# A gated cross-attention block in which the residual add leaves VectorE for ScalarE and GpSimd, with row-tiled mask matmuls and a packed key tile

## What was changed

The residual, one VectorE instruction for each tile that read the attention from PSUM, scaled it and added it to `xres`, becomes two: ScalarE copies the PSUM bank, scaled, into a new tile `attn` as its first work of a slot, and GpSimd adds `attn` to `xres` as its first. VectorE's second layer norm statistics move behind four MATCH_REPLACE8 of the slot. GpSimd's list is put in another order: the inverse deviation of the second layer norm comes ahead of the first's, and both come ahead of `new_state`, which used to open the even slot; `old_part_of` moves ahead of the `neg` add. On TensorE the three mask matmuls contract over 32 rows each, at different partitions, where they contracted over 128; the low part of the first gate is put behind the transposes; and two waits are for `attn_in` where they were for `x2_in`. The keys of a batch lie in 10 head columns, in which upper and lower partitions hold different heads, where they lay in 16. Declarations and changed counts are left out.

```diff
...
 HB = 6
-SCORE_TILES = ((0, P, 1, 2, 4, 2, 0), (0, 64, 0, 0, 4, 0, 0), (64, P, 0, 4, 4, 1, 0), (0, 64, 1, 0, 2, 0, 4), (64, P, 1, 6, 2, 1, 4))
+KW = 10
+KEY_COLS = ((0, 4), (4, KW))
+SCORE_TILES = ((0, P, 1, 6, 4, 2, 0), (0, 64, 0, 0, 4, 0, 0), (64, P, 0, 0, 4, 1, 0), (0, 64, 1, 4, 2, 0, 4), (64, P, 1, 4, 2, 1, 4))
+ROW_TILE = 32
 HEAD_RUNS = ((0, 4, 0), (4, 2, 8), (6, 4, 4), (10, 2, 14), (12, 4, 10))
...
 FIRST_HEADS = 12
+BEFORE_STATS = 4
 PART = (2, 2, 0, 1)
...
             pool.wait_ge(row_set, 1)
-            nc.gpsimd.memset(first_row[0:1], 1.0).then_inc(row_set, 1)
+            for a in range(3):
+                nc.gpsimd.memset(first_row[ROW_TILE * a:ROW_TILE * a + 1], 1.0).then_inc(row_set, 1)
+            pool.wait_ge(row_set, 4)
             pool.wait_ge(pool_set, 4)
...
             pool.wait_ge(pool_set, 9)
+            nc.gpsimd.tensor_tensor(kmask[:, 0:4], cmask[:, 0:4], cmask[:, 4:8], ALU.add).then_inc(pool_set, 1)
+            nc.gpsimd.tensor_tensor(kmask[:, 4:6], cmask[:, 0:2], cmask[:, 6:8], ALU.add).then_inc(pool_set, 1)
+            nc.gpsimd.tensor_copy(kmask[:, 6:KW], cmask[:, 2:6]).then_inc(pool_set, 1)
             for c in range(KC):
...
+            def residual(s):
+                at_least(pool, biased, s + 1)
+                at_least(pool, attn_in, s + 1)
+                nc.gpsimd.tensor_tensor(xres[:, s], xres[:, s], attn[:], ALU.add).then_inc(x2_in, 1)
             def slot(i, u):
                 t = 2 * i + u
-                k = i - 3
-                if u == 0 and there(k, IT):
-                    new_state(k)
+                if there(t - 2):
+                    residual(t - 2)
                 if u == 0 and there(i - 2, IT):
                     at_least(pool, gate_ps, 4 * (i - 2))
                     hold(pool, held, yT_in, i - 1)
                     nc.gpsimd.tensor_tensor(yTl[:], yT[:], yTh[:].bitcast(F32), ALU.subtract
                                             ).then_inc(yTl_in, 1)
+                if there(t - 2):
+                    inverse_deviation(t - 2, mv2, ve2, rs2, nm2, ln2_var, ln2_eps, rs2_in, rstd2, yhat_in)
                 if there(t + 4):
                     inverse_deviation(t + 4, mv1, ve1, rs1, nm1, ln1_var, ln1_eps, rs1_in, rstd1, xhat_in)
-                if there(t - 2):
-                    inverse_deviation(t - 2, mv2, ve2, rs2, nm2, ln2_var, ln2_eps, rs2_in, rstd2, yhat_in)
+                if u == 0 and there(i - 3, IT):
+                    new_state(i - 3)
+                if u == 1 and there(i - 2, IT):
+                    old_part_of(i - 2)
                 if there(t + 1):
...
                     state_low(i - 1)
-                if u == 1 and there(i - 2, IT):
-                    old_part_of(i - 2)
                 if u == 1 and slot_is(i, -1):
                     pool.wait_ge(keys_sb, KD)
                     for b in range(1, B):
                         for m in range(KD):
-                            nc.gpsimd.tensor_tensor(kbd[:, b, m], keysT[:, m, b:b + 1, :].broadcast_to([P, HC, NK]),
-                                                    cmask.rearrange("p (h o) -> p h o", o=1).broadcast_to([P, HC, NK]),
-                                                    ALU.mult).then_inc(kbd_set, 1)
+                            c0, c1 = KEY_COLS[m]
+                            nc.gpsimd.tensor_tensor(kbd[:, b, c0:c1],
+                                                    keysT[:, m, b:b + 1, :].broadcast_to([P, c1 - c0, NK]),
+                                                    kmask[:, c0:c1].rearrange("p (h o) -> p h o", o=1)
+                                                    .broadcast_to([P, c1 - c0, NK]), ALU.mult).then_inc(kbd_set, 1)
                 if u == 1 and slot_is(i, 0):
...
-                dve.wait_ge(pool_set, 9)
+                dve.wait_ge(pool_set, 12)
                 dve.wait_ge(keys_sb, KD)
                 for m in range(KD):
-                    nc.vector.tensor_tensor(kbd[:, 0, m], keysT[:, m, 0:1, :].broadcast_to([P, HC, NK]),
-                                            cmask.rearrange("p (h o) -> p h o", o=1).broadcast_to([P, HC, NK]),
-                                            ALU.mult).then_inc(kbd_set, 1)
+                    c0, c1 = KEY_COLS[m]
+                    nc.vector.tensor_tensor(kbd[:, 0, c0:c1], keysT[:, m, 0:1, :].broadcast_to([P, c1 - c0, NK]),
+                                            kmask[:, c0:c1].rearrange("p (h o) -> p h o", o=1)
+                                            .broadcast_to([P, c1 - c0, NK]), ALU.mult).then_inc(kbd_set, 1)
...
                     largest(top1, u, range(FIRST_HEADS))
-                if there(t - 2):
-                    s = t - 2
-                    at_least(dve, biased, s + 1)
-                    at_least(dve, attn_ps, s + 1)
-                    nc.vector.scalar_tensor_tensor(xres[:, bass.ds(s, 1), :],
-                                                   o_ps[:, D:2 * D].rearrange("p (o d) -> p o d", o=1),
-                                                   tg[:, 0:1], xres[:, bass.ds(s, 1), :], ALU.mult, ALU.add
-                                                   ).then_inc(x2_in, 1)
                 if there(t):
                     largest(top1, u, range(FIRST_HEADS, H)).then_inc(top1_in, 1)
+                if there(t):
+                    hold(dve, held, top1_in, t + 1)
+                    take_out(neg, top1, u, range(BEFORE_STATS))
                 if there(t - 2):
                     s = t - 2
                     hold(dve, held, x2_in, s + 1)
                     hold(dve, held, rstd2, s)
                     nc.vector.bn_stats(st2[:], xres[:, bass.ds(s, 1), :]).then_inc(ln2_stat, 1)
                 if there(t):
-                    hold(dve, held, top1_in, t + 1)
-                    take_out(neg, top1, u, range(H - FIRST_HEADS))
+                    take_out(neg, top1, u, range(BEFORE_STATS, BEFORE_STATS + 3))
                 if there(t - 2):
                     hold(dve, held, ln2_stat, t - 1)
                     nc.vector.bn_aggr(mv2[:], st2[:]).then_inc(ln2_var, 1)
                 if there(t):
-                    take_out(neg, top1, u, range(H - FIRST_HEADS, H)).then_inc(left_in, 1)
+                    take_out(neg, top1, u, range(BEFORE_STATS + 3, H)).then_inc(left_in, 1)
                 if u == 1 and slot_is(i, -1):
...
                 k = i - 2
+                if there(t - 2):
+                    s = t - 2
+                    at_least(act, x2_in, s)
+                    at_least(act, attn_ps, s + 1)
+                    nc.scalar.activation(attn[:], o_ps[:, D:2 * D], ACT.Copy, scale=tg[:, 0:1]).then_inc(attn_in, 1)
                 if there(t - 1):
                     s, v = t - 1, 1 - u
                     at_least(act, kept_in, s + 1)
                     nc.scalar.activation(kept[:, v], kept[:, v], ACT.Abs).then_inc(mag_in, 1)
-                if u == 0 and there(k - 1, IT):
-                    at_least(act, wfl_in, 8)
-                    gate(k - 1, 3)
                 if u == 0 and there(k, IT):
                     at_least(act, gate_ps, 4 * k)
                     at_least(act, yT_ps, k + 1)
                     nc.scalar.activation(yTh[:].rearrange("p k u n -> p (k u n)"), pt_ps[0][:], ACT.Copy)
                     nc.scalar.activation(yT[:].rearrange("p k u n -> p (k u n)"), pt_ps[0][:], ACT.Copy
                                          ).then_inc(yT_in, 1)
+                if u == 0 and there(k - 1, IT):
+                    at_least(act, wfl_in, 8)
+                    gate(k - 1, 3)
                 if u == 1 and there(t + 3):
...
                     products(dst, of_state(k, g, m) + of_input(g, m, with_high), stop=False)
-                    if g == 0 and m == 0:
-                        at_least(pe, yTl_in, k + 1)
                     done = products(dst, of_input(g, m, with_low), start=False)
                 if chunks[-1] == KD - 1:
                     done.then_inc(gate_ps, 1)
+            def first_gate_high(k):
+                products(gate_bank(k, 0)[:, 0:2 * P], of_state(k, 0, 0) + of_input(0, 0, with_high), stop=False)
+            def first_gate_low(k):
+                at_least(pe, yTl_in, k + 1)
+                products(gate_bank(k, 0)[:, 0:2 * P], of_input(0, 0, with_low), start=False)
...
                 elif j == 1:
-                    pe.wait_ge(x2_in, T)
+                    pe.wait_ge(attn_in, T)
                 else:
...
                     n = min(HB, H - HB * a)
-                    mm(s_ps[:, a, 0:n * NK], first_row[:],
-                       mbias[:, bass.ds((i + 1) // IB, 1), :].broadcast_to([P, n, NK]), start=True, stop=True)
+                    r = slice(ROW_TILE * a, ROW_TILE * (a + 1))
+                    mm(s_ps[:, a, 0:n * NK], first_row[r],
+                       mbias[r, bass.ds((i + 1) // IB, 1), :].broadcast_to([ROW_TILE, n, NK]), start=True, stop=True)
             def scores(i, v):
                 at_least(pe, q_in, i + 2)
```

(24 more changed lines are left out.)

## What the kernel has to compute

```python
def attn(q, ctx, mask, topk=64):
    qh, kh, vh = split(q @ wq.T + wq_b), split(ctx @ wk.T + wk_b), split(ctx @ wv.T + wv_b)
    scores = jnp.where(mask, einsum('bhqd,bhkd->bhqk', qh, kh) / 4, neg)
    vals, idx = jax.lax.top_k(scores, topk)              # the other scores become neg
    scores = jnp.full_like(scores, neg).at[..., idx].set(vals)
    return merge(softmax(scores) @ vh) @ wo.T + wo_b

def ffn(x):                                             # x: batch, 1024 rows, 256
    c = in_c                                             # scan over the 4 batches
    for xt in x:
        c = sigmoid(xt@wf.T + c@uf.T + bf) * c \
          + sigmoid(xt@wi.T + c@ui.T + bi) * tanh(xt@wc.T + c@uc.T + bc)
    return tanh(einsum('tbi,oi->tbo', x, wo) + c @ uo.T + bo)

x = x + tanh(g_xattn) * attn(layernorm(x), ctx_1024, mask)
x = x + tanh(g_ffn) * ffn(layernorm(x))
```

## Baseline

| what | value |
|---|---|
| median of 3 runs | 530.36 us (529.24 to 531.59) |
| the profiled execution: its time, its span | 529.28 us, 527.6 us |
| DVE (VectorE) busy | 496.0 us, 94% |
| PE (TensorE) busy | 450.5 us, 85% |
| POOL (GpSimd) busy | 317.3 us, 60% |
| ACT (ScalarE) busy | 288.1 us, 55% |
| chain of work that ended last | 83% DVE, 7% PE, 3% DMA |
| MAX8, all | 1,024 instructions, 151.4 us busy, or 0.148 us each |
| MATCH_REPLACE8, L493 | 1,024 instructions, 213.8 us busy, with 76.8 us of value loads: 0.284 us for each pair |
| `negmin` reductions in the steady part start at | 272.47, 286.63, 300.75 us: one slot is 14.1 us |
| masks, L934 PE | 96 matmuls, 24.1 us busy |
| GpSimd's 128x256 add of `tgbo`, L352 | mean 734 ns |
| ScalarE's 128x256 copy out of the same PSUM bank, L765 | mean 384 ns |

### One profiled run, no edit

The page is one execution under the profiler, slowest core; times in us unless marked ns, Lnnn a source line. Parts: engine busy times, 40 slices in busy tenths (PEclk is TensorE's granted clock), DMA queues, the critical chain, the costliest instruction groups (busy, mean ns, idle before and its releaser), DMA issues.

```text
span 527.6 us, 12044 instructions
## 1 busy us (share of the span) xinstructions
PE 450.5 (85%) x3260; PEld 396.8 (75%) x3260; DVE 496.0 (94%) x3429; ACT 288.1 (55%) x575; POOL 317.3 (60%) x411
## 2 busy tenths in 40 slices
PE   5776679998989898989899998989898989789960
PEld 3545457887878797979797887878797979688960
DVE  2699999999999999999999999999999999996777
ACT  2345446565656656465656565656656465536552
POOL 4693954474857566574747474857566564625744
PEclk9985788999999999999999999999999999979995
DMA  8532100000000000000000000000000000000224
GB/s 240 163 95 80 41 1 1 2 2 2 1 1 2 2 1 2 1 2 1 2 2 2 1 2 2 2 2 1 2 2 2 1 2 2 1 2 1 81 80 159
DMA packets 12865, 13.04 MB, mean 25 GB/s; under 512 B 1152, under 2 KB 12672, under 8 KB 12800
## 3 DMA queue, kind: packets, MB, share of 16 engines
q1 hardware_dynamic: 12800, 12.29, 7.5%
HBM read 8.10 MB, written 4.19 MB: 23 GB/s over the span
## 4 chain that ended last, share of the span: by engine, by line
DVE 83%; PE 7%; DMA 3%; issue 3%; SPq 1%; ACT 1%; POOL 0%; DVEq 0%; ACTq 0%
DVE top L487 26%; DVE kept L493 20%; DVE neg L493 20%; DVE negmin L533 8%; DMA xres<-x_dram 3%; PE s_ps L893 2%; PE g_ps L893 2%; DVE xres L509 2%; DVE st L519 2%; DVE xres L601 2%; DVE rden L549 1%; PE c_ps L1009 1%; DVE mv L570 1%; SPq L268 1%; PE pt_ps L862 1%
## 5 line engine op out<-in xcount | busy, mean ns | idle before, releaser
L487 DVE MAX8 top<-neg 128x8 f32<-128x77 f32 x1024 | 151.4, 219 | 0.0
L346 POOL TENSOR_TENSOR neg<-neg,negmin 128x1232 f32<-128x1232 f32 x32 | 72.0, 2251 | 64.4 <-DVE negmin L533 64.4
L493 DVE MATCH_REPLACE8 neg<-top,neg 128x77 f32<-128x77 f32 x512 | 107.1, 219 | 0.0
L493 DVE MATCH_REPLACE8 kept<-top,neg 128x77 f32<-128x77 f32 x512 | 106.7, 219 | 0.0
L1009 PE MATMUL c_ps<-vbd,probT 128*128 128x51 f32 (+2 forms) x640 | 76.4, 277 | 0.1
L1009 PEld LDWEIGHTS c_ps<-vbd,probT 128*128 128x128 f32 (+1 forms) x640 | 76.1, 196 | 0.2 <-ACT probT L648 0.2
L322 POOL TENSOR_SCALAR ve<-mv 128x1 f32<-128x1 f32 x64 | 17.4, 271 | 87.9 <-DVE mv L525 77.2
L648 ACT ACTIVATE probT<-pt_ps,escale 128x512 f32<-128x512 f32 x64 | 44.6, 699 | 42.7 <-PE pt_ps L862 42.7
L862 PE MATMUL pt_ps<-ident,kept 128*128 128x128 f32 x320 | 48.5, 284 | 14.0 <-issue 7.0
L698 ACT ACTIVATE kept<-kept 128x1232 f32<-128x1232 f32 x32 | 39.4, 1230 | 30.6 <-DVE kept L493 30.4
L941 PE MATMUL s_ps<-kbd,qT 64*128 64x154 f32 (+2 forms) x320 | 55.0, 399 | 0.0
(11 more groups left out here) (164 smaller groups left out, 1178.6 us busy)
## 6 DMA issues: line engine op xcount, KB each, us to landing
xres<-x_dram SPq DMA_DIRECT2D x16, 256.0 KB, 2.7
out_dram<-xres SPq DMA_DIRECT2D x16, 256.0 KB, 2.2
hpre<-w_ffn_dram SPq DMA_DIRECT2D x1, 2048.0 KB, 8.8
hpre<-w_attn_dram SPq DMA_DIRECT2D x1, 512.0 KB, 4.2
brow<-brows_dram SPq DMA_DIRECT2D x1, 384.0 KB, 4.2
hpre<-ctxT_dram SPq DMA_DIRECT2D x1, 308.0 KB, 3.1
wa<-w_attn_dram SPq DMA_DIRECT2D x1, 256.0 KB, 3.8
wa<-w_attn_dram SPq DMA_DIRECT2D x8, 32.0 KB, 2.6
```

The costliest lines, as they stand in the source:

```text
L346: nc.gpsimd.tensor_tensor(neg[:, v], neg[:, v], negmin[:, v].rearrange("p (h o) -> p h o", o=1) .broadcast_to([P, H, NK]), ALU.add).then_i ...
L487: done = nc.vector.max(top[:, h], neg[:, u, h])
L493: done = nc.vector.match_replace(dst[:, u, h], top[:, h], neg[:, u, h], -BIG)
```

## On the chip

Change in run time: -0.42%.

| | before | after |
|---|---|---|
| time of the launch, median | 530.33 us | 527.79 us |
| ratio to before | | 0.9958, 95% interval 0.9947 to 0.9969 |
| the profiled execution's span | 527.6 us | 525.7 us |
| one slot in the steady part | 14.1 us | 13.86 us |

What follows compares the result with a forecast made beforehand. The prediction took VectorE to bound the kernel: 530.4 us, less 13 for the residual, plus 1 for the tail and 1 for GpSimd's even slots, is about 519; it said 518.5 us, range 514 to 526.

Steps and rivals of the forecast that it cites:

- VectorE bounds the kernel: Steady part: VectorE is 94% busy, holds 83% of the chain of waits and hardly stands still between slots of 14.1 us.
- the instruction is worth 11.5 to 14.8 us: VectorE's residual over 32 tiles: 14.8 us by busy time (462 ns each), 11.5 us from start to start (0.36 us each).
- all of it would be kept in the steady part: VectorE's steady slots: the freed time, 13 us in the sum, comes off, less 1 us for GpSimd's even slots.
- the new pieces lie off the path outside the tail: Steady part: ScalarE's copy (0.38 us) and GpSimd's add (0.73 us) end about 2 us into a slot, statistics come at 3.5 us.
- the tail gives about 1 us back: Last tile: its residual already waits 2.7 us for TensorE, so the longer way, 1.1 us for 0.46 us, is exposed.
- GpSimd's new order is the tight place, 1 us: GpSimd's even slot: neg add ends at about 13.4 of 13.7 us, perhaps costing VectorE some tenths in 16 slots, 1 us.
- masks and keys bring next to nothing: TensorE loses some of 24.1 us of masks but has slack; packed keys touch the setup alone, under 1 us.

## Looking back

### Why the prediction was wrong

The forecast was 518.5 us, in a range of 514 to 526; the kernel took 527.79 us, a ratio of 0.9958 (0.9947 to 0.9969) to the kernel before. The main cause: VectorE, which sets the time, was relieved of an instruction worth 11.2 us, but some 8.7 us of that came back: 3.5 us as a wait of the first MATCH_REPLACE8 for the last MAX8 in every slot, 2.8 us as a wait at the first tile and 2.4 us in the tail. With three edits that take these waits away the changed kernel ran in 518.12 us.

- **That VectorE bounds the kernel and that the instruction is worth 11.5 to 14.8 us: right, at the lower end.** With the residual of 30 tiles simply left out of the kernel before, the time fell to 518.5 us, 11.2 us less, and the slot from 14.12 to 13.72 us. That is 0.37 us a tile, or 11.9 us for all 32 where the sum took 13, and near the 0.36 us read from start to start; the busy time of 0.46 us was too much, since the next instruction begins before this one ends.
- **That all of it would be kept in the steady part: wrong, and the largest single term.** The sum had no term for this: the prediction looked at who waits for whom between engines, and not at what moved together on VectorE. The layer norm statistics used to stand between the last MAX8 and the first MATCH_REPLACE8, which waits for that MAX8's result. They were moved four replacements down, and the wait lay open: 0.14 us in each slot (13.86 us; 13.72 us where the first replacements wait for the twelfth MAX8 and not the sixteenth, and with that edit alone 524.11 us, 3.5 us less by the ratio). The Trainium skill, VectorE: DVE Perf Modes, The DRAIN you can't avoid, says that a chain of eight copies on VectorE took the same time with a semaphore after each as with one at the end, and that a next operation which is not held starts earlier than the flush would let it. The trace agrees with the second: sixteen MAX8 start every 0.141 us though each lasts some 0.22 us. The first does not carry over to this chain: waiting for the last MAX8's result costs 0.14 us a slot, which work that does not need that result had hidden.
- **That the new pieces lie off the path outside the tail: right for the steady slots, wrong for the first tile.** In the steady part the residual is done 2.5 us before the statistics. But the first tile's residual stands in GpSimd's list behind eight splits of the gate weights, 9.88 us in a row, and VectorE waited 3.94 us. Before, it made this residual itself, at 56.02 us and without a wait, though the same block of splits ran on GpSimd. With the splits laid in three slots the wait was gone and the time 524.65 us, 2.8 us less.
- **That the tail gives about 1 us back: the mechanism right, the size too small.** It was 2.4 us: from ScalarE's absolute values of tile 30 to the end it took 64.1 us before and 66.5 us after. The longer way through two engines was counted, but not that the last copy out of PSUM stands behind four tanh of 2.19 us in ScalarE's list, so that it began at 486.41 us. With the last two residuals back on VectorE the tail was 63.9 us and the time 524.95 us. With the copy alone put ahead of the tanh the tail was 64.9 us and the time 526.89 us.
- **That GpSimd's new order is the tight place, 1 us: wrong.** The `neg` add, forecast to end 0.3 us ahead of VectorE's need, ended 1.2 us ahead, and VectorE never waited for it in the steady part. The order matters elsewhere: with the old one beside the new residual the steady slot was the same 13.86 us, and the time 533.48 us, since the tail was 4.7 us longer. There the residual, first in GpSimd's list, waited 7.96 us for ScalarE's copy with `new_state` behind it, the low part of `yT` came 3.4 us later, TensorE stood 1.91 us for it, and its clock was at half afterwards.
- **That masks and keys bring next to nothing: right.** Laid alone on the kernel before they gave a ratio of 0.9992 (0.9979 to 1.0004).

The account: 11.2 us taken off, 3.5 us given back by the wait behind the last MAX8, 2.8 us by the first tile and 2.4 us by the tail leave 2.5 us; 2.2 us were measured. The low part of the first gate and the order of ScalarE's list moved too; no run tested them alone, and the account leaves them little, within the 1.2 us to which a difference of two ratios is sure. GpSimd's add does not slow VectorE's instructions: with the add cut to one column (from 736 to 192 ns) the slot was 13.87 us, where it was 13.86 us.

### What to carry to other kernels

When an instruction leaves a saturated engine, look at what its neighbours wait for on that same engine: work that filled the time of a dependency is part of the price, and a wait can often be put on an earlier result. Steady slots do not show what a new dependency costs; go through the first and the last pass too, and in each in-order list look for the longest block of other work ahead of the new piece (here 9.88 us of weight splits and 2.19 us of tanh). Read an instruction's worth from start to start, not from its busy time.

### What the runs showed of the hardware

- VectorE's MAX8 on 128x77 start 0.141 us apart and last some 0.22 us; a value load that waits for the last of sixteen begins 2.36 us after the first start, one that waits for the twelfth 2.25 us.
- Three mask matmuls of 32 rows on different partitions took as long each as those of 128 rows (364 and 361 ns, with the masks and keys alone changed) and overlapped: 12.5 us busy in all for 24.1 us. The Trainium skill, TensorE: Matmul & The Clock Gate, Measured speedup vs the span model, gives 3.07 times for four row tiles; here three give 1.93 times by the busy time; no run here has four.
- With GpSimd's list in its old order TensorE stood 1.91 us in the tail for the low part of `yT`, until 482.39 us. Its granted clock was 1.00 from 476 to 482 us, 0.68 on the mean from 482 to 488 us and 0.50, the 1.2 GHz level, from 488 to 494 us. 48 gate matmuls that began at 491.52 us took 6.96 us for the 5.58 us they took before.
